# An expert layer with the two weight products turned round: fetched stationary weights, weighted rows, two landing halves

### What is the reference?

```python
xt = layernorm(x).reshape(-1, 128)
logits = xt @ gate_w.T + gate_b
top_v, top_i = jax.lax.top_k(logits, 2)
h0 = einsum('td,ehd->eth', xt, w0) + b0      # hidden 256
h1 = einsum('td,ehd->eth', xt, w1) + b1
act = h0 * silu(h1)
out_all = einsum('eth,edh->etd', act, w2) + b2
w = softmax(top_v)
x = x + tanh(g_ffn) * (w * out_all[top_i]).sum(over the two choices)
```

### Which lines change?

The two products of the first layer have the expert's weights as the stationary operand and the block as the moving one, in plain float32, so that hidden values come out transposed: the split of the block, the split of the weights and the second pair of transposes go. A block's weights, with its biases as four more columns, are fetched from DRAM for every block into a ring of 6 (264 KB each); `wb` is that ring. The biases of the hidden layer enter as per-partition operands. Each row's choice weight is computed while it is routed, travels in the row, and is applied in the loop; results are placed by the lower or the higher of the token's two expert numbers instead of by choice, with a token's rows ordered so that a partition's results lie together. The lower half is loaded once the blocks of experts 0 to 6 have landed, the higher half, in four parts, once those of expert 7 have; blocks that belong to no expert are waited for at the end only. The two best experts come from an instruction for the eight largest and one for their indices. The small matmuls ahead of the loop are 125. All blocks and results have buffers of their own.

```diff
+            def load_weights(j):
+                if j % 4 == 0:
+                    expert[j:j + 4] = four(e_i[0:1, j:j + 4], mybir.EngineType.SP, E - 1)
+                if j >= NW:
+                    sp.wait_ge(s_f6, 2 * (j - NW + 1))
+                sp.dma_start(wb[:, j % NW, :], w01[bass.ds(expert[j], 1), :, :].rearrange("a p n -> p (a n)")
+                             ).then_inc(s_wb[j % NW], 16)
+            def load_block(j):
+                if j % 4 == 0:
+                    first_row[j:j + 4] = four(r_i[0:1, j:j + 4], mybir.EngineType.SP, XS_ROWS - L)
+                sp.dma_start(xb[:, j, :], xs[bass.ds(first_row[j], L), :]).then_inc(s_xb[j], 16)
...
+            for j in range(NW):
+                load_weights(j)
             sp.wait_ge(s_padw, 16 * (E + 1))
             sp.wait_ge(s_scat, 16 * 2 * B)
-            def load_block(j):
-                sp.dma_start(xb[:, j % NX, :], xs[bass.ds(first_row[j % 4], L), :]).then_inc(s_xb[j % NX], 16)
+            for j in range(AHEAD):
...
             for j in range(NBLK):
...
+            def wait_landed(part):
+                for b in range(NS):
+                    sp.wait_ge(s_land[b], landed_least[part][b])
+            wait_landed(0)
+            sp.dma_start(yin[:, 0, :, :], yv[:, 0, :, :]).then_inc(s_yin[PARTS], 16)
+            wait_landed(1)
+            for c in range(PARTS):
+                b0, b1 = c * B // PARTS, (c + 1) * B // PARTS
+                sp.dma_start(yin[:, 1, b0:b1, :], yv[:, 1, b0:b1, :]).then_inc(s_yin[c], 16)
+            for c in range(PARTS):
+                b0, b1 = c * B // PARTS, (c + 1) * B // PARTS
                 sp.wait_ge(s_fin, c + 1)
-                sp.dma_start(ov[:, first:end, :], x_res[:, first:end, :]).then_inc(s_out, 16)
-            sp.wait_ge(s_out, 16 * len(CHUNKS))
+                sp.dma_start(ov[:, b0:b1, :], x_res[:, b0:b1, :]).then_inc(s_out, 16)
+            for b in range(NS):
...
+            for j in range(NBLK):
+                if j >= NS:
+                    pool.wait_ge(s_land[j % NS], 16 * (j // NS))
                 pool.wait_ge(s_f10, j + 1)
                 pool.indirect_dma_start(
-                    ys, bass.IndirectOffsetOnAxis(ap=xb[:, b, D:D + 1].bitcast(I32), axis=0),
-                    yb[:, b, :], None).then_inc(s_sc2[b], 16)
...
+                    ys, bass.IndirectOffsetOnAxis(ap=xb[:, j, D:D + 1].bitcast(I32), axis=0),
+                    yb[:, j, :], None).then_inc(s_land[j % NS], 16)
...
+            def Wth(g):
+                act.wait_ge(s_gap, g + 1)
+                act.activation(lean[:, g, :, :], gap[:, g, :, :], ACT.Tanh, scale=0.5).then_inc(s_lean, 1)
...
-            for e in range(E):
-                round_weights(e)
-            act.wait_ge(s_wts, 1)
-            act.activation(wd[:, 1, :], wd[:, 0, :], ACT.Exp).then_inc(s_wts, 1)
...
             def F2(j):
                 act.wait_ge(s_f1, j + 1)
-                act.activation(xh[:, j % 2, :], bank[j % 2][:, 0:128], ACT.Copy).then_inc(s_f2, 1)
+                act.activation(xT[:, j % 2, :], bank[j % 2][:, 0:128], ACT.Copy).then_inc(s_f2, 1)
 
             def F5(j):
-                act.wait_ge(s_f4, j + 1)
-                act.activation(sl[:, j % 2, :], bank[2 + j % 2][:, H:2 * H], ACT.Silu).then_inc(s_f5, 1)
-            def F8(j):
-                act.wait_ge(s_f7, j + 1)
-                act.activation(aT[:, j % 2, :], bank[4 + j % 2][:, 0:H], ACT.Copy).then_inc(s_f8, 1)
-            for k in range(-3, NBLK + 1):
-                stage(F8, k - 1)
+                for h in range(2):
+                    act.wait_ge(s_f4, 2 * j + h + 1)
+                    act.activation(sl[:, j % 3, h * 128:h * 128 + 128], h_bank(j, h)[:, 128:256],
+                                   ACT.Silu, bias=wb[:, j % NW, 2 * H + 2 + h:2 * H + 3 + h]).then_inc(s_f5, 1)
+            for k in range(-3, NBLK):
+                stage(F2, k + 3)
...
+            def R_max(g):
+                after("logits")
+                for j in range(G):
+                    ins = dve.max(top[:, j, :], lg[:, j, :])
+                did("largest", ins)
+            def R_idx(g):
+                after("largest")
+                for j in range(G):
+                    ins = dve.max_index(idx[:, j, :], top[:, j, :], lg[:, j, :])
+                did("index", ins)
+            def R_onehot(g):
+                after("index")
+                chosen = idx[:, :, 0:2].rearrange("p j (k a) -> p k j a", a=1).to_broadcast([128, 2, G, E])
+                experts = cst[:, C_EXP:C_EXP + E].rearrange("p (a b e) -> p a b e", a=1, b=1).to_broadcast([128, 2, G, E])
+                did("onehot", dve.tensor_tensor(oh[:, :, :, :], experts, chosen, ALU.is_equal))
+            def R_late(g):
+                did("late", dve.tensor_tensor(late[:, :, :], idx[:, :, 0:2], other(idx), ALU.is_gt))
+            def R_dest(g):
+                after("late")
+                dve.scalar_tensor_tensor(rows[:, G * g:G * g + G, :, D:D + 1].bitcast(I32).rearrange("p b k a -> p b (k a)"),
+                                         late[:, :, :], float(T), both_choices(dest[:, G * g:G * g + G]),
+                                         ALU.mult, ALU.add)
...
+            def W_gap(g):
+                after("largest")
+                dve.tensor_tensor(gap[:, g, :, :], top[:, :, 0:2], other(top), ALU.subtract).then_inc(s_gap, 1)
+            def W_rows(g):
+                dve.wait_ge(s_lean, g + 1)
+                if g == 0:
+                    dve.wait_ge(s_folded, 4)
+                dve.tensor_scalar(rows[:, G * g:G * g + G, :, D + 1:D + 2].rearrange("p b k a -> p b (k a)"),
+                                  lean[:, g, :, :], half_p, half_p, ALU.mult, ALU.add).then_inc(s_wts, 1)
...
-            for e in range(0, E):
-                weight_rest(e)
...
+            for part, e in enumerate((E - 2, E - 1)):
+                ins = dve.tensor_scalar(ends[:, part, :], cst[0:1, C_SEM:C_SEM + NS], bcum_row[:, e:e + 1], None, ALU.add)
+            link(ins)
+            link(dve.tensor_scalar(ends_n[:, :, :], ends[:, :, :], 1.0 / NS, (NS - 1.0) / NS - 0.498, ALU.mult, ALU.add))
+            dve.tensor_scalar(ends_i[:, :].rearrange("p (a b) -> p a b", a=2), ends_n[:, :, :], 16.0, None,
+                              ALU.mult).then_inc(s_ends, 1)
...
-            def F3(j):
-                p = j % 2
-                dve.wait_ge(s_f2, j + 1)
-                dve.tensor_tensor(xl[:, p, :], bank[p][:, 0:128], xh[:, p, :].bitcast(F32), ALU.subtract).then_inc(s_f3, 1)
...
-            def F10(j):
+            def F6(j):
+                for h in range(2):
+                    dve.wait_ge(s_f5, 2 * j + h + 1)
+                    dve.scalar_tensor_tensor(aT[:, j % 3, h * 128:h * 128 + 128],
+                                             h_bank(j, h)[:, 0:128],
+                                             wb[:, j % NW, 2 * H + h:2 * H + h + 1],
+                                             sl[:, j % 3, h * 128:h * 128 + 128], ALU.add, ALU.mult).then_inc(s_f6, 1)
+            def F10a(j):
                 b2e = b2_B[:, bass.ds(expert[j], 1), :].rearrange("p a d -> p (a d)")
                 dve.wait_ge(s_f9, j + 1)
-                if j >= NX:
-                    dve.wait_ge(s_sc2[j % NX], 16 * (j // NX))
-                dve.tensor_tensor(yb[:, j % NX, :], bank[6 + j % 2][:, 0:D], b2e, ALU.add).then_inc(s_f10, 1)
...
+                dve.tensor_tensor(yr[:, j % 2, :], bank[6 + j % 2][:, 0:D], b2e, ALU.add).then_inc(s_yr, 1)
+            def F10b(j):
+                dve.wait_ge(s_yr, j + 1)
+                dve.tensor_scalar(yb[:, j, :], yr[:, j % 2, :], xb[:, j, D + 1:D + 2], None,
+                                  ALU.mult).then_inc(s_f10, 1)
+            for k in range(0, NBLK + 2):
+                stage(load_expert, k - 1)
+                stage(F10a, k - 2)
+                stage(F6, k)
+                stage(F10b, k - 2)
+            dve.wait_ge(s_yin[PARTS], 16)
+            for c in range(PARTS):
+                b0, b1 = c * B // PARTS, (c + 1) * B // PARTS
+                ins = dve.tensor_tensor(x_res[:, b0:b1, :], x_res[:, b0:b1, :], yin[:, 0, b0:b1, :], ALU.add)
+                did(("early", c), ins)
+            for c in range(PARTS):
+                b0, b1 = c * B // PARTS, (c + 1) * B // PARTS
+                after(("early", c))
+                dve.wait_ge(s_yin[c], 16)
+                dve.tensor_tensor(x_res[:, b0:b1, :], x_res[:, b0:b1, :], yin[:, 1, b0:b1, :], ALU.add).then_inc(s_fin, 1)
...
             def F1(j):
-                pe.wait_ge(s_xb[j % NX], 16 * (j // NX + 1))
-                pe.transpose(bank[j % 2][:, 0:128], xb[:, j % NX, 0:D], ident).then_inc(s_f1, 1)
+                pe.wait_ge(s_xb[j], 16)
+                pe.transpose(bank[j % 2][:, 0:128], xb[:, j, 0:D], ident).then_inc(s_f1, 1)
 
             def F4(j):
 
-                p, e = j % 2, bass.ds(expert[j], 1)
+                pe.wait_ge(s_wb[j % NW], 16 * (j // NW + 1))
```

(201 more changed lines are left out.)

123 lines of the change are left out of this document (16 added, 107 removed).

### What did one profiled run look like?

How to read it: one execution, slowest core, us unless ns; L and a number is a source line. 1 busy time by engine, 2 the same in 40 slices (tenths; PEclk the granted TensorE clock), 3 DMA queues, 4 the chain that set the end, 5 groups by cost and what they waited for, 6 DMA issues and landing times.

```text
span 184.0 us, 3735 instructions
## 1 busy us (share of the span) xinstructions
PE 140.7 (77%) x1033; PEld 119.7 (65%) x1033; DVE 124.5 (68%) x555; ACT 93.9 (51%) x303; POOL 85.7 (47%) x105
## 2 busy tenths in 40 slices
PE   0787899999998788331897999999899899971000
PEld 0766899999998767221894777777677677750000
DVE  0474556999899989867873777577577767750374
ACT  3333368777866743328203566556556556640470
POOL 8421100311767887887720256645545645663000
PEclk9999699999999999955599999999999999999555
DMA  5999950000011011111514022323223232211896
GB/s 175 272 298 424 386 151 2 0 0 4 31 44 48 31 59 46 46 44 59 162 51 103 14 71 80 88 78 84 74 77 84 62 102 70 62 44 43 247 266 173
DMA packets 21802, 19.11 MB, mean 104 GB/s; under 512 B 3286, under 2 KB 19750, under 8 KB 21270
## 3 DMA queue, kind: packets, MB, share of 16 engines
q1 hardware_dynamic: 18358, 13.61, 24.9%
q0 software_dynamic: 2272, 4.72, 7.6%
q10 hardware_dynamic: 1152, 0.54, 1.1%
HBM read 12.06 MB, written 6.78 MB: 102 GB/s over the span
## 4 chain that ended last, share of the span: by engine, by line
PE 48%; DMA 13%; issue 12%; POOL 11%; DVE 8%; ACT 3%; SPq 2%; ACTq 1%; DVEq 0%; POOLq 0%
POOL xs_lists L357 7%; PE bank L1117 6%; PE bank L1072 5%; PE bank L1099 4%; PE bank L1100 4%; DMA xb<-xs_lists 4%; PE bank L1101 4%; PE bank L1110 4%; DMA y_rows<-yb,xb 4%; POOL rstd L340 3%; DMA pad_i<-in_pads 3%; DMA yin<-y_rows 3%; PE bank L1087 2%; PE bank L1103 2%; SPq L317 2%
## 5 line engine op out<-in xcount | busy, mean ns | idle before, releaser
L382 POOL DMA_INDIRECT y_rows<-yb,xb x39 | 37.3, 957 | 37.5 <-DVE yb L865 37.5
L357 POOL DMA_INDIRECT xs_lists<-rows,pos x32 | 31.8, 992 | 14.3 <-issue 12.0
L853 DVE TENSOR_TENSOR hb<-bank,b_B 128x256 f32<-128x256 f32 x39 | 16.5, 424 | 20.7 <-ACT sl L517 20.7
L1117 PE MATMUL bank<-w_f,aT 128*128 x156 | 24.0, 276 | 1.1 <-ACT aT L521 1.1
L340 POOL TENSOR_TENSOR rstd<-var,halfn 128x2 f32<-128x2 f32 x16 | 11.5, 720 | 27.9 <-DVE var L575 27.7
L517 ACT ACTIVATE sl<-bank 128x256 f32<-128x256 f32 x39 | 14.9, 383 | 18.2 <-PE bank L1103 18.2
L1117 PEld LDWEIGHTS bank<-w_f,aT 128*128 128x128 f32 x156 | 20.6, 192 | 1.6 <-issue 1.6
L1099 PE MATMUL bank<-w_h,xh 128*128 x39 | 18.7, 480 | 0.6 <-DVE xl L846 0.6
L513 ACT ACTIVATE xh<-bank 128x128 fp32r<-128x128 f32 x39 | 10.8, 277 | 13.9 <-PE bank L1087 13.9
L521 ACT ACTIVATE aT<-bank 128x256 f32<-128x256 f32 x39 | 15.0, 385 | 2.5 <-PE bank L1110 2.5
L858 DVE TENSOR_TENSOR ab<-hb,sl 128x256 f32<-128x256 f32 x39 | 16.2, 415 | 0.1
(11 more groups left out here) (178 smaller groups left out, 364.6 us busy)
## 6 DMA issues: line engine op xcount, KB each, us to landing
w_f<-in_w SPq DMA_DIRECT2D x3, 1024.0 KB, 8.9
xb<-xs_lists SPq DMA_DIRECT2D x39, 66.0 KB, 1.9
b_B<-in_b SPq DMA_DIRECT2D x1, 1024.0 KB, 13.3
yin<-y_rows SPq DMA_DIRECT2D x8, 128.0 KB, 3.3
yin<-y_rows SPq DMA_DIRECT2D x4, 256.0 KB, 4.0
x_res<-in_x SPq DMA_DIRECT2D x3, 256.0 KB, 7.1
y_rows<-yb,xb POOLq DMA_INDIRECT x39, 2.7
b_B<-in_b SPq DMA_DIRECT2D x1, 512.0 KB, 13.9
```

The lines of the kernel that those rows point to most:

```text
L357: pool.indirect_dma_start(xs, bass.IndirectOffsetOnAxis(ap=pos[:, g, k, j:j + 1], axis=0), rows[:, G * g + j, k, :], None).then_inc(s_scat ...
L382: pool.indirect_dma_start(ys, bass.IndirectOffsetOnAxis(ap=xb[:, b, D:D + 1].bitcast(I32), axis=0), yb[:, b, :], None).then_inc(s_sc2[b], 16)
L853: dve.tensor_tensor(hb[:, p, :], bank[2 + p][:, 0:H], b0e, ALU.add).then_inc(s_f6a, 1)
L1117: ins = pe.matmul(bank[6 + p][:, 0:D], aT[:, p, h * 128:h * 128 + 128], w2_f[:, e, h, :].rearrange("p a n -> p (a n)"), start=(h == 0), st ...
```

### How long did it take before?

| | us |
|---|---|
| median of 3 runs (lowest to highest) | 187.31 (186.98 to 190.13) |
| the profiled execution, its own time | 185.78 |
| its span in the trace | 184.0 |
| PE busy in the span | 140.7 |
| DVE busy | 124.5 |
| ACT busy | 93.9 |
| POOL busy | 85.7 |

### What was predicted before the run?

The prediction took TensorE to bound the kernel in the block loop and summed 187.3 - 5.5 (loop) - 12 (tail) - 1 (earlier start) = 169 us, range 162 to 178, with chance 0.90 of faster by over 2%.

### Faster or slower?

Run time went up by 3.6%.

| | before | with the change |
|---|---|---|
| median of 4 runs, us (lowest to highest) | 187.14 (185.91 to 190.13) | 195.60 (192.43 to 198.78) |
| ratio, 95% interval | | 1.036 (1.020 to 1.052) |
| profiled execution: own time, span, us | 185.78, 184.0 | 196.69, 194.9 |

The kernel became slower. The ratio compares the faster runs alone (of the four with the change 192.43 and 194.51 us), and the profiled execution with the change is one of the two longer ones.

What follows compares the result with a forecast made beforehand.

Steps and rivals of the forecast that it cites:

- the scatters ahead of the loop stay: First stage, ahead of the block loop: the GpSimd scatters there were taken to remain, with no loss of time put on them.
- the shorter routing starts the loop 1 us sooner: Ahead of the loop: shorter routing and the missing weight split may start the loop 1 us sooner.
- 5.5 us less from 1.46 instead of 1.60 us a block: Block loop on TensorE: three float32 product pairs and one transpose take 1.46 us, not 1.60; about 5.5 us over 39 blocks.
- the six blocks of lead hide the fetches: Block loop: 264 KB fetched per block adds 180 GB/s and lengthens landings, but six blocks of lead should hide that.
- fetches that bind at 2.24 us a block: Rival, block loop: fetches bind, loop grows by 25 us, time ends near 200 us; chance 0.05 of slower by over 2%.
- 12 us less, down to 7.6 of additions and store: Behind the loop: eight additions, 4.6 us, and a 3 us store leave 7.6 us, a gain of about 12.
- the 20 us of before: Behind the old loop: last result at 163.95 us, span end at 184.0, so 20 us of landing, loading, weighting and storing.
- loaded well before the end: Tail: the lower half is loaded during the loop, so only eight additions and the store were counted behind it.
- not 0.57: Tail: each of eight additions was put at about 0.57 us, 4.6 us together.
- 18.5 less: Whole kernel: gains of 5.5 in the loop, 12 behind it and 1 at the start, from 187.3 to 169 us.

### Why was the prediction wrong?

**The main cause.** The kernel became slower because the new 128x4 tanh stands at the wrong place in ScalarE's order of work in the first stage. The prediction held that the scatters ahead of the loop stay and that the shorter routing starts the loop 1 us sooner; that step failed. It looked at how much routing work there is, and not at which engine's queue the new work stands in and behind what. The tanh's input was ready at 51.07 us, but it ran at 56.27, right behind a copy that waits for TensorE; VectorE waited 12.9 us for it in all, TensorE 11.4 us for the mix (the gated sum of the two attention results) that VectorE then made late, and the last scatter went out 17.7 us later (92.05 to 109.77), 1.9 of which were there before the first tanh ran. With that one instruction moved to the head of ScalarE's iteration the changed kernel took 179.4 us, 3.6% faster than the one before instead of 3.6% slower; with a tanh at the late place, its input and its reader added to the kernel before, that one took 208.1 instead of 186.2 us.

Even with the tanh moved that step fails, by a little. Counted from that copy's first run, where no tanh has run yet, to the last scatter, the first stage took 64.6 us before, 80.5 with the change and 66.7 with the tanh moved (in two profiles): its place cost 13.8 us, and the stage stays 2.1 us longer than before, not 1 us shorter. Which of the new instructions cost these 2.1 us was not separated.

The Trainium skill's page "Advanced Engine Details and Errata", section "Sequencer and Instruction Queues", has a sequencer read one instruction after another into its engine's queue, where each waits for its semaphores. This trace agrees: the tanh, ready 5.2 us before, started only behind the copy.

**The clock made it worse.** In 84 to 100 us TensorE's granted clock was 0.78 before the change (0.50, its lower level of 1.2 GHz, for the first part, then full behind the small matmuls) and 0.56 after it, where the first stage still ran and TensorE kept stopping. The busy tables of that stretch, before and after:

```profile
84.00:100.00 16.00, 11.74 (x151) 10.50 (x151) 10.16 (x37) 4.87 (x11) 6.88 (x7) 0.78 0.36 98
```

```profile
84.00:100.00 16.00, 8.23 (x35) 6.85 (x33) 8.87 (x54) 2.98 (x10) 9.23 (x10) 0.56 0.09 31
```

With the tanh moved and nothing else, the same stretch shows 0.76, so the fall came with the waits and is not a cause beside them; in 50 to 58 us, still at full clock, the wait had already made one group's iteration 8.5 us long, against 6.7 for the same group before and 7.3 with the tanh moved. What share of the loss the clock has was not separated.

**The loop came out as forecast, in part by luck.** Forecast was 5.5 us less from 1.46 instead of 1.60 us a block. From the first hidden product to the last result it took 5.1 us less in the changed kernel, and 5.7 us less with the tanh moved. But a block takes 1.52 us, which is 0.08 less and not 0.14, some 3 us over 39 blocks. The rest came from things the forecast did not have. The old loop had pauses: its scatters stand 2.51 and 2.43 us apart at 131.86 and 147.31 us, where TensorE waited for a block load, and with the tanh moved no two are more than 1.93 apart; and from the 36th scatter to the last result it takes 1.9 us instead of 3.9. Against that, with the tanh moved the first two blocks' hidden products took 1.87 and 1.89 us instead of 0.90 to 1.03: TensorE had no work between the small matmuls' end at 96.7 us and the first block at 100.9, and its granted clock was 0.50 in 102 to 105 us. That the six blocks of lead hide the fetches was right too: with all fetches by block left out, the loop took the same 62.4 us. So the way in which the prediction let the time end on the slow side, fetches that bind at 2.24 us a block, was the wrong one.

**The tail was mis-sized.** Forecast was 12 us less, down to 7.6 of additions and store; it was 4.3 us less with the tanh moved. First, the 20 us of before were read from a result at 163.95 us on the chain, behind which two more blocks came: the last result was at 166.60, and the tail 17.4 us. Second, the lower half was taken to be loaded well before the end, and its landing and the higher half's to cost nothing; experts 0 to 6 hold 34 of the 36 blocks that these inputs need (counted from their routing), so the 1 MB load starts at 161.98 and lands at 167.1, while the last result is ready at 164.18. While it runs, the last needed scatter takes 5.2 us instead of 2.6 until the loads behind it can start. Third, four additions of 512 columns take 2.50 us, 0.63 each, not 0.57. The 13.1 us that are left with the tanh moved are 3.3 from the last result to the loads of the higher half, 3.5 to its first addition, 2.9 of additions and 3.4 to the end: the first two were put at nothing.

**The start was left out.** With the tanh moved, the first hidden product still comes 3.2 us later than before the change (101.73 against 98.49), 0.5 us of it from the last scatter (the longer first stage, in part hidden by its earlier begin in that profile) and the rest from the last scatter's issue to the first product, where scatters and first block land beside six fetches. In one profile without fetches 2.0 us of that were gone; what holds the rest was not settled. So the sum with the tanh moved is +3.2 - 5.7 - 4.3 = -6.8 us, and the spans differ by 6.7 (177.3 and 184.0), where 18.5 less was forecast.

### What carries over to other kernels?

When a change puts a small step on another engine inside a software pipeline, write down what stands ahead of it in that engine's program and what stands behind its reader: its price is that wait, once an iteration, and not its 0.2 us. A stage whose engines feed each other in a ring passes every such wait on, so a tiny instruction goes where its input has just come in and long before its reader. Read the end of a stage from the last instruction in the timeline, and not from a link of the chain; and an early load that is large shares the DMA engines with the last small ones that everything waits for.

### What did the runs show of the hardware?

- A 1 MB load in flight doubled the time from a 64 KB scatter's issue to the work that waits for its landing: 5.23 us beside 2.60, one profile each (4.67 in the changed kernel itself, with that load in flight too). The Trainium skill's page "DMA: Bandwidth & Descriptors", section "Queues, rings and completion order", says that each DMA engine goes round its queues a packet at a time; that a scatter from GpSimd's queue has to share with a load from SyncE's agrees with these two numbers, which do not show the packets' order.
- In 140 to 150 us of the changed kernel the DMA engines carried fetches, block loads and scatters at 91% busy and 256 GB/s while TensorE was busy all the time; with the tanh moved the loop took 62.4 us with the fetches and without them. The median landings of block loads and scatters were 2.8 and 3.6 us, and 2.0 and 2.3 without the fetches.
